# First transfers in order of need, joined constants, loads by batch and new engine orders in an attention and feed-forward kernel

## The edit

The step lists of all engines are new. The transfers of x and of the values are steps of one batch each. The gate constants, the small vectors and the four weights are steps of their own in the queue's list, and each weight has its own semaphore. The two gate kernels are joined on the host into one array laid out by partition, the gate biases into one column, and the five vectors into one array. The gate constants come in two transfers instead of six, the other small ones in three instead of seven. The semaphores of the broadcast rows go round by four. The first wait of TensorE for VectorE's zeros is moved to its first o step. The buffer u_eps is dropped, and u_norm takes its place.

```diff
     "tensor": """
-        0.xt.0.0 0.xt.0.1 0.xt.1.0 0.xt.1.1 0.gate 0.gsum 0.cols 1.xt.0.0 1.xt.0.1 0.sx.0.0 0.sx.0.1 0.sx.0.2 1.xt.1.0 1.xt.1.1 0.u.0.0 0.sx.0.3
-        0.sx.1.0 0.u.0.1 0.sx.1.1 0.u.0.2 0.sx.1.2 0.sx.1.3 0.u.0.3 1.gate 0.u.1.0 0.u.1.1 1.gsum 0.u.1.2 2.xt.0.0 0.u.1.3 2.xt.0.1 1.cols 2.xt.1.0
-        2.xt.1.1 2.gate 2.gsum 1.sx.0.0 1.sx.0.1 1.sx.0.2 1.sx.0.3 1.sx.1.0 1.u.0.0 1.u.0.1 1.u.0.2 1.u.0.3 1.sx.1.1 1.sx.1.2 1.sx.1.3 1.u.1.0 1.u.1.1
-        0.nt.0 0.nt.1 1.u.1.2 1.u.1.3 0.v.0 0.q.0 0.k.0 0.q.1 0.s.0.0 0.v.1 0.k.1 0.k.2 2.cols 0.v.2 0.k.3 3.xt.0.0 0.v.3 3.xt.0.1 3.xt.1.0 3.xt.1.1
-        0.s.0.1 0.pt.0.0 0.s.1.0 2.sx.0.0 3.gate 0.pt.0.1 2.u.0.0 3.gsum 0.s.1.1 2.sx.0.1 2.sx.0.2 1.nt.0 1.nt.1 2.sx.0.3 2.sx.1.0 2.u.0.1 1.q.0 1.k.0
...
+        0.xt.0.0 0.xt.0.1 0.xt.1.0 0.xt.1.1 0.gate 0.gsum 1.xt.0.0 1.xt.0.1 1.xt.1.0 1.xt.1.1 0.cols 1.gate 1.gsum 0.sx.0.0 0.sx.0.1 0.sx.0.2 0.sx.0.3
+        0.u.0.0 0.sx.1.0 0.u.0.1 0.u.0.2 0.sx.1.1 0.u.0.3 0.sx.1.2 0.u.1.0 0.sx.1.3 0.u.1.1 0.u.1.2 0.u.1.3 2.xt.0.0 1.cols 2.xt.0.1 1.sx.0.0 2.xt.1.0
+        2.xt.1.1 2.gate 1.u.0.0 2.gsum 1.sx.0.1 1.sx.0.2 1.sx.0.3 1.sx.1.0 1.u.0.1 1.u.0.2 1.u.0.3 1.sx.1.1 1.u.1.0 1.sx.1.2 1.sx.1.3 1.u.1.1 1.u.1.2
+        0.nt.0 0.nt.1 1.u.1.3 0.v.0 0.v.1 0.q.0 0.k.0 0.q.1 0.v.2 0.s.0.0 2.cols 0.k.1 0.v.3 0.k.2 3.xt.0.0 0.k.3 3.xt.0.1 2.sx.0.0 3.xt.1.0 0.s.0.1
+        3.xt.1.1 0.s.1.0 3.gate 2.sx.0.1 1.nt.0 2.sx.0.2 1.nt.1 0.s.1.1 3.gsum 1.q.0 1.k.0 0.pt.0.0 1.k.1 1.q.1 0.pt.0.1 1.k.2 2.u.0.0 0.pt.0.2
...
     "scalar": """
-        0.xt.0.0 0.xt.0.1 0.xt.1.0 0.xt.1.1 0.gate 0.gsum 0.lsg 0.cols 1.xt.0.0 1.xt.0.1 0.dec.0.0 0.dec.0.1 0.dec.0.2 1.xt.1.0 1.xt.1.1 0.u.0.0
-        0.dec.0.3 0.dec.1.0 0.u.0.1 0.dec.1.1 0.dec.1.2 0.u.0.2 0.dec.1.3 0.u.0.3 0.u.1.0 1.gate 0.u.1.1 1.gsum 0.u.1.2 1.lsg 2.xt.0.0 0.u.1.3
-        2.xt.0.1 1.cols 2.xt.1.0 2.xt.1.1 1.dec.0.0 2.gate 1.dec.0.1 1.dec.0.2 1.dec.0.3 2.gsum 1.dec.1.0 1.dec.1.1 1.u.0.0 1.u.0.1 1.u.0.2 1.dec.1.2
...
+        0.xt.0.0 0.xt.0.1 0.xt.1.0 0.xt.1.1 0.gate 0.gsum 0.lsg 1.xt.0.0 1.xt.0.1 1.xt.1.0 1.xt.1.1 0.cols 1.gate 1.gsum 1.lsg 0.dec.0.0 0.dec.0.1
+        0.dec.0.2 0.dec.0.3 0.dec.1.0 0.dec.1.1 0.u.0.0 0.u.0.1 0.dec.1.2 0.u.0.2 0.u.0.3 0.u.1.0 0.dec.1.3 0.u.1.1 0.u.1.2 0.u.1.3 2.xt.0.0 1.cols
+        1.dec.0.0 1.dec.0.1 2.xt.0.1 2.xt.1.0 1.dec.0.2 1.dec.0.3 2.xt.1.1 1.dec.1.0 1.dec.1.1 2.gate 2.gsum 1.u.0.0 2.lsg 1.dec.1.2 1.u.0.1 1.u.0.2
...
     "vector": """
-        0.xs.0 0.xs.1 0.lsg 0.scan 1.xs.0 1.xs.1 0.sx.0.0 0.sx.0.1 0.sx.0.2 0.ustat.0.0 0.sx.0.3 0.sx.1.0 0.ustat.0.1 0.sx.1.1 0.sx.1.2 0.ustat.0.2
-        0.sx.1.3 2.xs.0 0.ustat.0.3 2.xs.1 1.lsg 0.ustat.1.0 0.ustat.1.1 0.ustat.1.2 1.scan 0.ustat.1.3 0.tail_a 0.cen.0 0.cen.1 0.nrm.0 0.x1s.0
-        0.nrm.1 0.x1s.1 1.sx.0.0 1.sx.0.1 1.sx.0.2 1.sx.0.3 1.sx.1.0 3.xs.0 2.lsg 1.sx.1.1 1.sx.1.2 1.sx.1.3 1.ustat.0.0 1.ustat.0.1 1.ustat.0.2
...
+        0.xs.0 0.xs.1 0.gw 1.xs.0 0.lsg 1.xs.1 0.scan 2.xs.0 1.lsg 1.scan 0.sx.0.0 0.sx.0.1 0.sx.0.2 0.sx.0.3 0.sx.1.0 2.xs.1 0.ustat.0.0 0.ustat.0.1
+        0.sx.1.1 0.sx.1.2 0.ustat.0.2 0.ustat.0.3 0.ustat.1.0 0.sx.1.3 0.ustat.1.1 0.ustat.1.2 0.ustat.1.3 0.tail_a 0.cen.0 1.sx.0.0 0.cen.1 0.nrm.0
+        0.x1s.0 0.nrm.1 0.x1s.1 1.sx.0.1 1.sx.0.2 2.lsg 1.sx.0.3 1.ustat.0.0 1.sx.1.0 3.xs.0 1.sx.1.1 1.ustat.0.1 1.sx.1.2 0.bias 1.ustat.0.2 1.sx.1.3
+        3.xs.1 1.ustat.0.3 1.ustat.1.0 1.ustat.1.1 1.ustat.1.2 1.ustat.1.3 1.tail_a 1.cen.0 2.scan 1.cen.1 1.nrm.0 0.s.0.0 1.nrm.1 1.x1s.0 1.x1s.1
...
     "gpsimd": """
-        0.xs.0 0.xq.0 0.xs.1 0.xq.1 1.xs.0 1.xq.0 1.xs.1 0.sel.0 1.xq.1 0.sel.1 2.xs.0 2.xs.1 2.xq.0 2.xq.1 0.tail_a 1.sel.0 1.sel.1 0.rs 0.xn.0
-        0.xn.1 3.xs.0 1.tail_a 2.sel.0 0.x12.0 3.xq.0 3.xs.1 3.xq.1 0.pn.0.0 0.x12.1 1.rs 1.xn.0 1.xn.1 2.sel.1 0.pn.0.1 1.x12.0 0.pn.1.0 1.x12.1
...
+        0.xs.0 0.xq.0 0.xs.1 0.xq.1 1.xs.0 1.xq.0 1.xs.1 1.xq.1 2.xs.0 0.sel.0 0.sel.1 2.xq.0 2.xs.1 2.xq.1 1.sel.0 1.sel.1 0.tail_a 0.rs 0.xn.0
+        0.xn.1 3.xs.0 3.xq.0 0.x12.0 3.xs.1 3.xq.1 1.tail_a 0.x12.1 2.sel.0 1.rs 1.xn.0 1.xn.1 0.pn.0.0 1.x12.0 2.sel.1 0.pn.0.1 0.pn.1.0 4.xs.0
...
     "sync": """
-        0.ldx 0.ldxr 0.ldkx 0.ldvx 1.ldx 0.ms 0.mb.0 0.mb.1 1.ldkx 2.ldx 2.ldkx 1.ldxr 1.ms 1.ldvx 3.ldx 1.mb.0 1.mb.1 3.ldkx 2.ldvx 2.ms 2.mb.0
-        2.mb.1 4.ldx 3.ms 3.mb.0 3.mb.1 0.st 2.ldxr 4.ldkx 5.ldx 3.ldvx 4.ms 1.st 4.mb.0 5.ldkx 3.ldxr 4.mb.1 4.ldvx 6.ldx 5.ms 5.mb.0 5.mb.1 2.st
-        6.ldkx 4.ldxr 5.ldvx 7.ldx 6.ms 6.mb.0 3.st 5.ldxr 6.mb.1 6.ldvx 7.ldkx 4.st 6.ldxr 7.ms 7.mb.0 7.mb.1 7.ldvx 5.st 7.ldxr 6.st 7.st
+        0.ldx.0 0.ldx.1 0.gatec 0.ldkx 0.ldvx.0 1.ldx.0 1.ldx.1 1.ldkx 0.ldw.0 0.ms 2.ldx.0 0.mb.0 0.mb.1 0.ldvx.1 2.ldx.1 0.vecs 1.ms 1.mb.0 1.mb.1
+        0.ldxr 2.ldkx 1.ldvx.0 1.ldvx.1 3.ldx.0 0.ldw.1 3.ldx.1 0.ldw.2 1.ldxr 0.ldw.3 2.ldvx.0 2.ms 2.mb.0 2.mb.1 3.ldkx 4.ldx.0 4.ldx.1 2.ldvx.1
+        3.ms 3.mb.0 3.mb.1 3.ldvx.0 0.st 4.ldkx 2.ldxr 3.ldvx.1 5.ldx.0 4.ms 4.mb.0 5.ldx.1 1.st 4.mb.1 3.ldxr 5.ldkx 4.ldvx.0 6.ldx.0 6.ldx.1 5.ms
+        4.ldvx.1 5.mb.0 5.ldvx.0 5.mb.1 7.ldx.0 2.st 6.ldkx 4.ldxr 5.ldvx.1 7.ldx.1 3.st 5.ldxr 6.ms 7.ldkx 6.ldvx.0 6.mb.0 6.ldvx.1 6.mb.1 7.ms
+        7.mb.0 7.mb.1 4.st 7.ldvx.0 6.ldxr 7.ldvx.1 5.st 7.ldxr 6.st 7.st
     """,
...
-        qb, kb, vb, nw, nb, qb_s = (sb(n, [P, C]) for n in ("qb", "kb", "vb", "nw", "nb", "qb_s"))
+        vec = sb("vec", [P, 5, C])
+        qb, kb, vb, nw, nb = (vec[:, k] for k in range(5))
+        qb_s = sb("qb_s", [P, C])
...
-        gate_raw = prob[:, 0, 0].rearrange("p u k -> p (u k)")[:, 0:6 * C * NH].rearrange("p (g c h) -> p g c h", g=2, c=3 * C)
+        gate_raw = prob[:, 0, 0].rearrange("p u k -> p (u k)")[:, 0:6 * C * NH].rearrange("p (c r) -> p c r", c=3 * C)
         ob_raw = prob[0:1, 1, 0].rearrange("p u k -> p (u k)")
 
 
-        x_consts, gate_in, consts_in, weights_in = sem("x_consts"), sem("gate_in"), sem("consts_in"), sem("weights_in")
+        gate_in, consts_in = sem("gate_in"), sem("consts_in")
+        weight_in = [sem(f"weight_in{k}") for k in range(4)]
         pool_consts, dve_zeros, gate_ready, bias_ready = sem("pool_consts"), sem("dve_zeros"), sem("gate_ready"), sem("bias_ready")
 
         x_loaded = [sem(f"x_loaded{b}") for b in range(PB)]
         kx_loaded = [sem(f"kx_loaded{k}") for k in range(2)]
-        vx_loaded = sem("vx_loaded")
+        vx_loaded = [sem(f"vx_loaded{b}") for b in range(PB)]
         xr_loaded = [sem(f"xr_loaded{k}") for k in range(2)]
         m_saved = sem("m_saved")
-        mb_loaded = [sem(f"mb_loaded{b}") for b in range(PB)]
+        mb_loaded = [sem(f"mb_loaded{k}") for k in range(2 * PB)]
         stored = [sem(f"stored{k}") for k in range(2)]
 
         bank_filled, attn_filled = sem("bank_filled"), sem("attn_filled")
...
-            def ldx(p):
-                for b in range(PB):
-                    wait(sp, xqt_ready, 4 * p - 2 + 2 * b if p else 0)
-                    sp.dma_start(x_in[:, b * T:(b + 1) * T], x_d[p, b]).then_inc(x_loaded[b], 16)
+            def ldx(p, b):
+                wait(sp, xqt_ready, 4 * p - 2 + 2 * b if p else 0)
+                sp.dma_start(x_in[:, b * T:(b + 1) * T], x_d[p, b]).then_inc(x_loaded[b], 16)
 
             def ldkx(p):
                 wait(sp, c_ready, 8 * (p - 1))
                 sp.dma_start(kx_t[p % 2][:], ctxt_d[p]).then_inc(kx_loaded[p % 2], 16)
 
-            def ldvx(p):
-                wait(sp, u_ready, 8 * p)
-                for g in range(G):
-                    sp.dma_start(vx[:, g, :, 0:DH], ctx_d[p, :, g, :].rearrange("q (h d) -> q h d", h=NH)).then_inc(vx_loaded, 16)
+            def ldvx(p, b):
+                wait(sp, u_ready, 8 * p - 4 + 4 * b if p else 0)
+                for g in range(b * T, (b + 1) * T):
+                    sp.dma_start(vx[:, g, :, 0:DH], ctx_d[p, :, g, :].rearrange("q (h d) -> q h d", h=NH)).then_inc(vx_loaded[b], 16)
 
             def ldxr(p):
                 wait(sp, stored[p % 2], 32 * (p // 2))
...
             def ms(p):
                 sp.wait_ge(m_ready, p + 1)
                 for b in range(PB):
-                    wait(sp, mb_loaded[b], 16 * (p - 1))
+                    wait(sp, mb_loaded[(PB * p + b) % 4], 16 * (p // 2))
                 sp.dma_start(m_rows[p % 2], g_max[:]).then_inc(m_saved, 16)
 
             def mb_step(p, b):
                 k = PB * p + b
                 sp.wait_ge(m_saved, 16 * (p + 1))
                 wait(sp, u_ready, NH * (k - NMB + 1))
-                sp.dma_start(mb[k % NMB][:, :, 0:S], m_rows[p % 2][b * NH:(b + 1) * NH].partition_broadcast(P)).then_inc(mb_loaded[b], 16)
+                sp.dma_start(mb[k % NMB][:, :, 0:S], m_rows[p % 2][b * NH:(b + 1) * NH].partition_broadcast(P)).then_inc(mb_loaded[k % 4], 16)
 
             def st(p):
                 sp.wait_ge(o_added, 2 * p + 2)
                 for b in range(PB):
                     sp.dma_start(out_d[p, b], xr[p % 2][:, b * T:(b + 1) * T]).then_inc(stored[p % 2], 16)
 
-            def consts():
```

(84 more changed lines are left out.)

123 lines of the change are left out of this document (62 added, 61 removed).

## The computation

```python
q = layernorm(x); k = v = ctx                       # 16 x 256 x 512, 4 heads of 128
g = concat(q, k, v)                                 # gates: two small products, 1536 -> 4
ig, fg = g @ igate_kernel + igate_bias, g @ fgate_kernel + fgate_bias
cs = cumsum(log_sigmoid(fg))                        # along the tokens
log_D = where(causal, cs[s] - cs[t] + ig[t], -inf)
D = exp(log_D - max(log_D)); C = (q k^T / sqrt(128)) * D
C = C / (max(|sum(C)|, exp(-max(log_D))) + 1e-6)
x = x + head_layernorm(C v) * outnorm_scale         # first half
y = layernorm(x)                                    # second half
yn = layernorm(y, norm_w, norm_b)
# token block e of 4 uses only the first 512 / 2**e features of yn
q, k, v = (yn[..., :m] @ w[:, :m].T + b for w, b in (q_w, k_w, v_w))
attn = softmax(q k^T * 512**-0.5) v                 # 8 heads of 64, all 256 tokens
x = x + y + pad(attn[..., :m] @ o_w[:m, :m] + o_b[:m])
```

## Where the time went without the edit

| | before |
|---|---|
| measured, median of 3 | 508.66 us |
| the profiled execution's own time | 511.64 us |
| span of the profile | 509.8 us |
| TensorE busy | 447.6 us (88%) |
| VectorE, ScalarE, GpSimd busy | 294.4, 293.6, 234.7 us |
| granted TensorE clock, mean | 0.961 |
| data moved in the first two slices of 12.7 us | 203 and 377 GB/s |
| VectorE, mean of one: product of scores and decay (L526), head statistics (L533) | 553, 281 ns |
| VectorE, mean of one: centring (L567), normalising and adding x (L580) | 405, 376 ns |
| VectorE, two row statistics (L498) together | 1.30 us |

### Profiler output for the unedited kernel

How to read it: one execution, slowest core, us unless ns; L and a number is a source line. 1 busy time by engine, 2 the same in 40 slices (tenths; PEclk the granted TensorE clock), 3 DMA queues, 4 the chain that set the end, 5 groups by cost and what they waited for, 6 DMA issues and landing times.

```text
span 509.8 us, 9088 instructions
## 1 busy us (share of the span) xinstructions
PE 447.6 (88%) x2992; PEld 330.5 (65%) x2992; DVE 294.4 (58%) x839; ACT 293.6 (58%) x801; POOL 234.7 (46%) x434
## 2 busy tenths in 40 slices
...
GB/s 203 377 186 234 180 245 5 166 84 83 25 19 37 276 145 83 318 15 84 1 43 279 176 1 42 18 271 87 126 81 73 54 143 24 3 0 1 0 70 97
DMA packets 52880, 55.50 MB, mean 109 GB/s; under 512 B 5537, under 2 KB 38369, under 8 KB 52834
## 3 DMA queue, kind: packets, MB, share of 16 engines
...
## 4 chain that ended last, share of the span: by engine, by line
PE 64%; DVE 11%; POOL 8%; DMA 6%; issue 5%; SPq 2%; ACT 2%; DVEq 0%; ACTq 0%; POOLq 0%
PE gen L756 51%; PE attn L756 5%; PE gen L906 4%; DVE um L567 3%; DMA kx_t<-in_ctx_t 3%; DVE xr L580 3%; DMA mb<-m_rows 2%; POOL xn L445 2%; POOL prob L458 1%; PE gen L767 1%; POOL r L399 1%; DVE neg_max L596 1%; PE gen L824 1%; POOL mb L419 1%; POOL xr L450 1%
## 5 line engine op out<-in xcount | busy, mean ns | idle before, releaser
L458 POOL TENSOR_SCALAR prob<-prob,p_inv 128x256 f32<-128x256 f32 x128 | 61.3, 497 | 85.2 <-DVE p_inv L601 85.2
L596 DVE TENSOR_REDUCE neg_max<-attn 128x4 f32<-128x1024 f32 x32 | 38.9, 1219 | 74.9 <-PE attn L756 74.8
L724 ACT ACTIVATE prob<-attn,neg_max 128x256 f32<-128x256 f32 x128 | 58.7, 481 | 14.1 <-DVE neg_max L596 13.7
L756 PE MATMUL gen<-wv,n 128*128 128x512 f32 x128 | 60.7, 605 | 1.9 <-ACT xq_t L630 1.9
L756 PE MATMUL gen<-n,wk 128*128 128x256 f32 (+1 forms) x320 | 61.5, 345 | 0.2 <-ACT n L633 0.2
L526 DVE SCALAR_TENSOR_TENSOR mb<-gen,mb 128x384 f32<-128x384 f32 x64 | 34.9, 553 | 44.6 <-PE gen L756 31.9
L756 PEld LDWEIGHTS gen<-n,wk 128*128 128x128 f32 x320 | 50.7, 195 | 6.3 <-issue 1.9
L756 PE MATMUL gen<-xq_t,kx_t 128*128 128x256 f32 (+1 forms) x256 | 54.7, 352 | 0.0
L756 PEld LDWEIGHTS gen<-xq_t,kx_t 128*128 128x128 f32 x256 | 46.1, 205 | 11.4 <-issue 6.9
L756 PE MATMUL gen<-vx,mb 128*128 128x129 f32 x384 | 51.6, 278 | 0.1
L756 PEld LDWEIGHTS gen<-vx,mb 128*128 128x128 f32 x384 | 47.0, 192 | 6.4 <-issue 5.0
...
## 6 DMA issues: line engine op xcount, KB each, us to landing
...
```

The costliest lines, as they stand in the source:

```text
L458: ins = pool.tensor_scalar(prob[:, b, s, u], prob[:, b, s, u], p_inv[:, b, j, u, i:i + 1], 1.0, ALU.mult, ALU.mult)
L596: dve.tensor_reduce(neg_max[:, b, j].rearrange("p u i -> p (u i)"), attn[n % 2][:].rearrange("p u (i k) -> p u i k", i=2), AX.X, ALU.max, ...
L724: ins = act.activation(prob[:, b, 2 * j + i, u], attn[n % 2][:, u, i * S:(i + 1) * S], ACT.Exp, bias=neg_max[:, b, j, u, i:i + 1], accum_o ...
L756: return pe.matmul(dst, lhs, rhs, start=first, stop=last, skip_group_check=True)
```

## A guess before measuring

It took TensorE to be at its limit between about 100 and 450 us. Gains of 11.5 (keys), 9 (second gap) and 2 us (smaller waits) made 22.5 us off 508.7, so 486 us, range 477 to 497.

## On the chip

Change in run time: -6.0%.

With the change the kernel took 477.32 us, the median of four runs (477.05 to 477.5), beside 507.78 us (506.73 to 508.92) of the kernel before on the same chip: a ratio of 0.940, 95% interval 0.937 to 0.943. That is 30.5 us faster. The profiled execution of after took 477.5 us, with a span of 475.7 us, so the two profiles lie 34.1 us apart, 3.6 more than the times. The profiled execution of before (511.64 us) lay 3.9 us above the median, at a mean granted clock of 0.961; other executions of the same kernel beside the experiments took 506.5 to 512.8 us at mean clocks between 0.961 and 0.985. So some of the difference between the profiles belongs to that execution and not to the change.

What follows compares the result with a forecast made beforehand.

Steps and rivals of the forecast that it cites:

- The direction: Whole kernel: chances given as faster 0.92, same 0.03, slower 0.05.
- the tail: Last 60 us of the kernel, where only orders differ; the change can act there, but the sum has no gain for it.
- the part up to pair 0's second half: First 92 us, where TensorE waits: 11.5 + 9 = 20.5, and 2 from smaller waits, 22.5 us off.
- The keys: Start of the kernel: keys there by about 10 us, gate starts near 15 us, 11.5 us earlier, all carried on.
- The second gap: Pair 2's gsum: its 11.16 us wait goes with pair 1's earlier scan; VectorE's work on pair 0 leaves about 9 back.
- small waits around it: Smaller waits around 60 to 66 us: 2 us gained.
- The later stages: Later in the kernel: they keep their 15 us or so of idle, give or take 5.
- The way to the other side: Finer interleaving adds 3 us for each of 8 pairs, 5 in the tail, 5 of the second gap returned: 515 us.
- The constants: Gate loads at the start: named only as two small loads ahead of the keys, with no term in the sum.

## Looking back

### Why the time fell more than the sum said, and why the range held only just

**The main cause.** The change is worth 30.5 us because the new loads and the new engine orders act together. The first gate matmul starts at 14.8 us in place of 26.7, TensorE's waits ahead of pair 0's second half fall by 20 us (its first transposes of xn move from 92.2 to 72.4 us with the same 45 us of work done), and the later orders take another 10 to 11 us off. Neither half gives the whole: the new loads with the old orders took 507.2 us (ratio 0.994 to the kernel before), the keys alone moved ahead of the weights 506.3 us (0.992), the new orders with the weights ahead of the keys 485.8 us (0.953), and all together 477.3 us (0.940). So the larger part, 24 us of 508 by the ratio 0.953, belongs to the new orders with the loads that go with them, and the place of the keys adds 6.5 to 9 us once those orders are there. How much the new engine orders would give with the whole old list of loads was not measured.

**The direction, and what bounds the kernel, were right.** The prediction took TensorE to be at its limit from 100 to 450 us and looked for the gain in the waits of the first 92 us and in the tail. It gave 486 us with a range of 477 to 497; 477.3 lies at the very edge. That it lies inside is luck: the part up to pair 0's second half was forecast at 22.5 us and gave about 20 (the new lists up to there, the old ones behind, had a ratio of 0.960), and this excess of some 2 us made up for a part of the 10 to 11 us that the later lists gave and that stood in the sum as nothing. With the first part sized right, the forecast would have been some 488.5 us and a range of the same width would have begun at 479.5.

**The keys: right about the gate, wrong in carrying the gain on.** The prediction had the gate start near 15 us, 11.5 us earlier, because only x and two small gate loads would stand ahead of the keys; it started at 14.83. It then carried the 11.5 us through to the end. In the trace of after 8.3 us of them are left at the first scores and 7.3 at the first product with the values, where all of pair 1's transposes now stand in between and wait 6.00 us for their own x. With the keys alone moved forward in the kernel before, the wait for the keys turned into 11.52 us for pair 1's x, and only 0.8% was gained. The step "the gate starts earlier, so all starts earlier" fails where another load of the same queue is needed next. The Trainium skill, page "DMA: Bandwidth & Descriptors", section "Queues, rings and completion order", says that on each DMA engine the descriptors of a queue are consumed in ring order. The traces fit this: in the kernel before the keys issued at 9.98 us behind xr and the weights, 5 MB, landed 16.43 us later, and no load of keys in the first 60 us of the kernel after took over 7.7 us.

**The second gap: about right in size, the reason only in part.** The prediction expected 9 of the 11.16 us that pair 2's gsum had waited, and 2 us from small waits around it, 11 in all. Between the first product with the values and the transposes of xn the kernel after gained 12.5 us (44.4 us before, 31.9 after). That VectorE would then set the time was right: in the chain of after, its centring, normalising and statistics of pair 0 and GpSimd's part lead to the transposes at 72.41 us. The reason given, the early scan of pair 1, is only a part: with that scan put back late the kernel took 482.4 us, 3 to 5 us more, through a wait of 10.88 us for pair 2's keys, which the queue issues behind the saving of pair 1's maxima. What an in-order queue holds back behind a waiting entry was not in the prediction.

**The later stages: the step that was mis-sized.** The prediction let the stages behind the first transposes keep their 15 us of idle time, give or take 5, and counted no gain there. From there to the end the profiles show 417.6 us before and 403.3 after. With the new lists only up to the transposes of xn and the old ones behind them the kernel took 488.9 us, a ratio of 0.960, and its span was 11.4 us longer than with all the new lists. That is close to the 486 us that was forecast, so the forecast was in effect that of the first part. The mistake was to read a TensorE that is busy 98.76 of 100 us as one that no order can help. Against the kernel with the old later lists, whose mean clock was the same within 0.002, 6.4 us of the gain are idle time and 5.0 us busy time, for the same 2992 matmuls. Why the busy time fell is not explained here: matmuls are pipelined and their ends modelled, and no experiment took the later lists apart.

The 9.5 us of busy time by which the profiles of the kernels before and after differ in these stages are more than that, and a part of them is the clock, which was not the same in all kernels with these later orders. Before, TensorE waited 2.13 us at 450 us for xn of pair 7, and then the granted clock was 0.50, which is 1.2 GHz, from 455 to 460 us, where ten matmuls of the keys' projection took 3.68 us; in the kernel after ten such matmuls take 1.91 us at a clock of 1.00. But with the new loads and the old engine orders the same wait of 2.13 us stood there, the clock stayed at 1.00 and the ten matmuls took 1.98 us, while with the keys alone moved forward they took 3.69 us again. So this half clock does not come with the old orders each time.

**The way to the other side.** The prediction feared that finer interleaving adds 3 us of waits for each of 8 pairs, 5 in the tail and 5 in the second gap, and put that at 515 us; by these terms it is 520. Nothing of it was seen: TensorE's idle time behind the first transposes of xn fell from 14.8 to 10.1 us.

**The constants.** The prediction gave the joined constants nothing, and that holds: with six gate loads in place of two the kernel took 477.5 us, with the keys issued 4.1 us later and the gate unmoved at 14.80 us. The Trainium skill, page "DMA: Bandwidth & Descriptors", section "Rules for kernel authors", advises to coalesce many small transfers, since under 64 KB one mostly pays overhead. The later issue of the keys is there in the trace, but it lies in the shadow of the statistics and transposes of x.
